# Transposing the expert activations on TensorE instead of in 32x32 blocks on VectorE and ScalarE

## Chip, cores and metric

The kernel runs on one core of one Trainium2 chip. The metric is the device time in microseconds (us) of one execution, as the median of several runs. Before the change it is 1713.38 us (3 runs, 1713.11 to 1713.8).

## What is computed

The input is 4 x 1024 tokens of 256 features in fp32. Two residual blocks follow each other. The first is a selective scan (a state-space layer), the second a mixture of 8 experts with a shared expert, each with layer norms around it:

```
x = x + layernorm(scan_layer(layernorm(x)))
h = layernorm(x)
top_p, top_i = softmax(top_k(h @ gate_w, 2))          # 2 of 8 experts for each token
g = h @ Wg[e];  u = h @ Wu[e]                         # 256 -> 704, for each chosen expert e
d = (silu(g) * u) @ Wd[e]                             # 704 -> 256
x = x + layernorm(sum(top_p * d) + shared_expert(h))
```

The change touches only the two lines of `g`, `u` and `d`: the product `silu(g) * u` has tokens on the partitions, and the last matmul needs its 704 inner features there.

## The kernel before

**Two stages.** A scan stage (up to about 1122 us of the trace) computes the first block, the router and the shared expert in 8 chunks of 512 tokens. While it runs, it writes each token twice, grouped by expert, into `expert_in_scratch` in HBM. An expert stage then works through `NT` = 71 tiles of 128 such rows, each tile with one expert. A tail then sums, norms and writes out. The change lies in the expert stage alone.

**A tile.** Tile t is gathered by GpSimd (POOL) from `expert_in_scratch` into `xt` (L1365, four buffers). TensorE turns it (L1235, two 128x128 transposes into bank `bX`), ScalarE copies the result to `xtT` (L1413). TensorE multiplies by Wg (`pe_gate`, into the two banks `bG`, named bA in the trace) and by Wu (`pe_up`, into the two banks `bU`, named bH), both through L1213, as 4 matmuls of 352 columns each. An fp32 matmul stands as two records in the trace. ScalarE takes silu of the first (L1407, into `sgm`), VectorE multiplies the two (L1431, into `hm`, named arena_t).

**The turn of `hm`.** `dve_turn` transposes 32x32 blocks on VectorE: one instruction in place over the blocks of the last two quarters of each 128 (L1261), then 8 instructions from `hm` to `hT` that put the first two quarters in their partitions (L1267). `act_place` on ScalarE copies the other two quarters to their partitions, 8 copies (L1277). Then `pe_down` (L1244) multiplies the 6 slices of `hT` by Wd into one of two banks `bD`, 6 matmuls of 256 columns, 12 records. VectorE scales the result by the router's weight into `yt` (L1439), and POOL adds it to `sum_scratch` with an indirect DMA (L1371).

**Order.** Each engine runs its own program; semaphores join them. TensorE's order in `pe_tiles` is: gate(t), up(t), turn-in(t+1), down(t-1). VectorE's is: the two small instructions of the router's weight (`dve_gate`), multiply(t), turn(t), scale(t-1). ScalarE's is: place(t-1), silu(t), copy of the turned input (t+1). POOL gathers tile t+2 and then scatters tile t-1; the gather waits until three of the scatters before it (up to tile t-2) are complete, and each scatter until the one before it is. The SyncE queue (SP) loads `x1s` from HBM in 8 transfers of 512 KB after the 8th down (L1340).

**The end.** After the last down, the last scatter must be complete before SP loads `sum_scratch` back and the last layer norm runs.

Of the kernel before, what the change touches and what calls it, by code (L numbers as in the profile page):

```python
# [9 lines left out]
ALU = mybir.AluOpType  # L10
# [3 lines left out]
P = 128  # L14
DM = 256
# [5 lines left out]
FI = 704  # L21
# [5 lines left out]
KD = DM // P  # L27
# [7 lines left out]
EW = 2 * KD * FI + (FI + P - 1) // P * DM  # L35
# [3 lines left out]
FIT = [(t * P, min(P, FI - t * P)) for t in range((FI + P - 1) // P)]  # L39
# [25 lines left out]
THIRD = (0, 1, 2, 2)  # L65
AHEAD_ACT, AHEAD_POOL, AHEAD_ROW = NA - 1, 3, 12
NR = NB = 4
NF, NX, BLK = len(FIT), 4, 32
UT = 4
NU = NTOK // P // UT  # L70

# [71 lines left out]
def program(nc, sem, sb, top, x_rows, out_rows, norm_w, in_proj_w, conv_w, dt_w, dt_b, A_log, B_w, C_w, D_skip,  # L143
            out_proj_w, gate_w, Wg, Wu, Wd, Sg, Su, Sd, b_d, x1_d, sh_d, xs_d):
    def bank(name):
        return top.enter_context(nc.psum_tensor(name, [P, 512], F32))

    ident = sb("ident", [P, P])
# [8 lines left out]
    arena = sb("arena", [P, E * EW])  # L157
# [33 lines left out]
    hm = take(2, FI)  # L191
    yt = take(2, DM)
# [74 lines left out]
    bA = [bank(f"bA{i}") for i in range(NA)]  # L267
    bH = [bank(f"bH{i}") for i in range(NH)]
    bY = bank("bY")
    A = [bank(f"A{i}") for i in range(NQ)]  # L270
# [911 lines left out]

    hT = sb("hT", [P, 2, NF, P])
    gt = sb("gt", [P, 2])
    bX, bG, bU, bD = A[0], bA, bH, [A[1], A[2]]

    s_wt = sem("s_wt")
    s_in = [sem(f"s_in{i}") for i in range(NX)]
    s_tx = sem("s_tx"); s_kx = sem("s_kx"); s_g = sem("s_g"); s_gu = sem("s_gu"); s_si = sem("s_si"); s_h = sem("s_h")
    s_hb = sem("s_hb"); s_th = sem("s_th"); s_pl = sem("s_pl"); s_dn = sem("s_dn"); s_yt = sem("s_yt"); s_ys = sem("s_ys")  # L1190


    acc = arena[:, 0:NU * UT * DM].rearrange("p (u j d) -> p u j d", u=NU, j=UT)
# [13 lines left out]
    def pe_expert(e, t):  # L1207
        return e.value_load(tab[0:1, 0, t:t + 1], min_val=0, max_val=E - 1)

    def pe_inner(e, ex, t, o, banks, s_):  # L1210
        for f in range(2):
            for k in range(KD):
                i = e.matmul(banks[f][:, 0:FH], xtT[:, t % 2, k, :], arena[:, bass.ds(ex * EW + (o + k * FI + f * FH), FH)],  # L1213
                             start=(k == 0), stop=(k == KD - 1))
        i.then_inc(s_, 1)

    def pe_gate(e, t, ex):
        e.wait_ge(s_wt, ex * 80 + 80)
        e.nop(nofuse=True)
        e.wait_ge(s_kx, t + 1)  # L1220
        if t:
            e.wait_ge(s_si, t)
        pe_inner(e, ex, t, 0, bG, s_g)

    def pe_up(e, t, ex):
        if t:
            e.wait_ge(s_h, t)
        pe_inner(e, ex, t, KD * FI, bU, s_gu)

    def pe_turn_in(e, t):  # L1230
        e.wait_ge(s_in[t % NX], 16 * (t // NX + 1))
        if t:
            e.wait_ge(s_kx, t)
        for k in range(KD):
            i = e.transpose(bX[:, k * P:(k + 1) * P], xt[:, t % NX, k * P:(k + 1) * P], ident[:])  # L1235
        i.then_inc(s_tx, 1)

    def pe_down(e, t, ex):
        e.wait_ge(s_th, t + 1)
        e.wait_ge(s_pl, t + 1)  # L1240
        if t >= 2:
            e.wait_ge(s_yt, t - 1)
        for q in range(NF):
            i = e.matmul(bD[t % 2][:, 0:DM], hT[:, t % 2, q, :], arena[:, bass.ds(ex * EW + (2 * KD * FI + q * DM), DM)],  # L1244
                         start=(q == 0), stop=(q == NF - 1))
        i.then_inc(s_dn, 1)

    def blocks(t, q, a):
        n = (FI // BLK - q + P // BLK - 1) // (P // BLK)
        return (hT[q * BLK:(q + 1) * BLK, t % 2, 0:n, a * BLK:(a + 1) * BLK],
                hm[a * BLK:(a + 1) * BLK, t % 2, :].rearrange("p (b i) -> p b i", i=BLK)[:, q::P // BLK, :])

    def dve_turn(e, t):
        e.wait_ge(s_h, t + 1)
        n = FI // P
        h = hm[:, t % 2, 0:n * P].rearrange("p (f q) -> p f q", q=P)[:, :, 2 * BLK:P]  # L1260
        e.transpose(h, h).then_inc(s_hb, 1)  # L1261
        if t >= 2:
            e.wait_ge(s_dn, t - 1)
        for q in (0, 1):
            for a in range(P // BLK):
                out, in_ = blocks(t, q, a)
                i = e.transpose(out, in_)  # L1267
        i.then_inc(s_th, 1)

    def act_place(e, t):  # L1270
        e.wait_ge(s_hb, t + 1)
        if t >= 2:
            e.wait_ge(s_dn, t - 1)
        for q in (2, 3):
            for a in range(P // BLK):
                out, in_ = blocks(t, q, a)
                i = e.copy(out, in_)  # L1277
        i.then_inc(s_pl, 1)

    def dve_gate(e, t):
        x_ = xt[:, t % NX, :]
        g = gt[:, t % 2:t % 2 + 1]
        e.wait_ge(s_in[t % NX], 16 * (t // NX + 1))
        if t >= 2:
            e.wait_ge(s_yt, t - 1)
        e.tensor_scalar(g, x_[:, I1:I1 + 1], te[:, t:t + 1], x_[:, P1:P1 + 1], ALU.is_equal, ALU.mult).then_inc(s_gm, 1)
        e.wait_ge(s_gm, t + 1)
        e.tensor_tensor(g, g, x_[:, P2:P2 + 1], ALU.max).then_inc(s_gt, 1)  # L1290
# [31 lines left out]
    def act_root(e, u):  # L1322
        e.wait_ge(s_va, u + 1)
        e.activation(rr[:, u, :], va3[:, u, :], ACT.Ln).then_inc(s_rl, 1)
        e.wait_ge(s_rl, u + 1)
        e.activation(rr[:, u, :], rr[:, u, :], ACT.Exp, scale=-0.5).then_inc(s_rr, 1)

    def act_norm(e, u):
        e.wait_ge(s_nm, u + 1)
        for q in range(UT):  # L1330
            e.activation(acc[:, u, q, :], acc[:, u, q, :], ACT.Identity, scale=rr[:, u, q:q + 1], bias=nm[:, u, q:q + 1]).then_inc(s_no3, 1)
# [44 lines left out]
    def pe_tiles(e):  # L1376
        for b in range(NQ):
            e.wait_ge(free[b], max(n for i, n in PLACE.values() if i == b))
        e.wait_ge(s_tab, 1)
        pe_turn_in(e, 0)  # L1380
        ex = None
        for t in range(NT + 1):
            last = ex
            if t < NT:
                ex = pe_expert(e, t)
                if t:
                    last = pe_expert(e, t - 1)
                pe_gate(e, t, ex)
            elif t:
                last = pe_expert(e, t - 1)  # L1390
            if t < NT:
                pe_up(e, t, ex)
            if t + 1 < NT:
                pe_turn_in(e, t + 1)
            if t:
                pe_down(e, t - 1, last)

    def act_tiles(e):
        for t in range(-1, NT + 1):
            if t >= 1:  # L1400
                act_place(e, t - 1)
            if 0 <= t < NT:
                e.wait_ge(s_g, t + 1)
                if t >= 2:
                    e.wait_ge(s_h, t - 1)
                for f in range(2):
                    i = e.activation(sgm[:, t % 2, f * FH:(f + 1) * FH], bG[f][:, 0:FH], ACT.Silu)  # L1407
                i.then_inc(s_si, 1)
            if t + 1 < NT:
                e.wait_ge(s_tx, t + 2)  # L1410
                if t + 1 >= 2:
                    e.wait_ge(s_gu, t)
                e.copy(xtT[:, (t + 1) % 2, :, :].rearrange("p k q -> p (k q)"), bX[:, 0:KD * P]).then_inc(s_kx, 1)  # L1413
        e.preload_act_table_set(LOGEXP)
        for u in range(NU + 1):
            if u < NU:
                act_root(e, u)
            if u:
                act_norm(e, u - 1)

    def dve_tiles(e):
        for t in range(NT + 1):
            if t < NT:
                dve_gate(e, t)
            if t < NT:
                e.wait_ge(s_si, t + 1)
                e.wait_ge(s_gu, t + 1)
                if t >= 2:
                    e.wait_ge(s_pl, t - 1)
                for f in range(2):  # L1430
                    i = e.tensor_tensor(hm[:, t % 2, f * FH:(f + 1) * FH], sgm[:, t % 2, f * FH:(f + 1) * FH], bU[f][:, 0:FH], ALU.mult)  # L1431
                i.then_inc(s_h, 1)
                dve_turn(e, t)
            if t:
                e.wait_ge(s_dn, t)
                if t >= 3:
                    e.wait_ge(s_ys, 16 * (t - 2))
                e.wait_ge(s_gt, t)
                e.tensor_scalar(yt[:, (t - 1) % 2, :], bD[(t - 1) % 2][:, 0:DM], gt[:, (t - 1) % 2:(t - 1) % 2 + 1], None, ALU.mult).then_inc(s_yt, 1)  # L1439
        for u in range(NU + 2):  # L1440
            if u < NU:
                dve_stats(e, u)
            if u >= 2:
                dve_out(e, u - 2)
# [13 lines left out]
    @block.scalar  # L1458
    def _(e):
        act_scan(e)  # L1460
        act_tiles(e)

    @block.tensor
    def _(e):
        pe_scan(e)
        pe_tiles(e)

    @block.vector
    def _(e):
        dve_scans(e)  # L1470
        dve_tiles(e)
# [23 lines left out]
```

## Time and profile before

| what | value |
|---|---|
| median of 3 runs | 1713.38 us |
| the profiled execution's own time | 1713.8 us |
| its span, first to last instruction | 1712.0 us |
| around the span | 1.8 us |
| mean granted clock of TensorE | 0.956 of full |
| TensorE matmuls busy | 1500.3 us, 88% |
| VectorE busy | 1353.0 us, 79% |
| ScalarE busy | 1000.6 us, 58% |
| GpSimd busy | 1043.6 us, 61% |

Busy shares are averages over both stages. A record of a TensorE matmul lasts longer than its place in the stream, so the step from one start to the next is what it costs in a dense run. The granted clock is a share of full speed: 1.0 is 2.4 GHz, 0.5 is 1.2 GHz.

### The profile page before, as it was taken

To read this page: it belongs to the slowest core of one execution; us is meant where nothing else is said; L and a number is where in the kernel's file an instruction comes from. 1 tells how busy PE (TensorE), PEld (TensorE's weight loads), DVE (VectorE), ACT (ScalarE), POOL (GpSimd) and SP (SyncE) were. 2 spreads that over 40 slices of the span, in tenths; PEclk is the share of its full clock that TensorE was granted. 3 is DMA by queue.
4 is the path that set the end of the run, shared out by engine and by line. 5 is a ranking of instruction groups with operands and counts; after the bars stand their busy time and mean duration, and the time that the engine had idled before them with its cause. 6 is when DMAs were issued, how large, how long until landed. Compare 5 with 4: busy or idle time off the path is not lost.

```text
span 1712.0 us, 23925 instructions
## 1 busy us (share of the span) xinstructions
PE 1500.3 (88%) x6642; PEld 996.5 (58%) x6642; DVE 1353.0 (79%) x2425; ACT 1000.6 (58%) x1977; POOL 1043.6 (61%) x1233
## 2 busy tenths in 40 slices
PE   5888699899999998998998668699999999999990
PEld 2355455555655655745655555467677777777760
DVE  2199999899999899999899998256576676676665
ACT  3456667667668668659668564334454454454454
POOL 0478869979979879879889886312222322322224
PEclk9889899999999999999999968799999999999995
DMA  3011111311211221221211752523322222222216
GB/s 114 32 50 38 50 43 51 108 46 51 81 62 38 82 56 38 85 59 36 83 51 44 232 166 73 169 51 75 91 38 35 37 37 36 36 38 36 37 30 202
DMA packets 84398, 116.23 MB, mean 68 GB/s; under 512 B 11120, under 2 KB 58576, under 8 KB 84272
## 3 DMA queue, kind: packets, MB, share of 16 engines
q1 hardware_dynamic: 63344, 82.94, 16.0%
q0 software_dynamic: 16704, 27.57, 8.3%
q10 hardware_dynamic: 4224, 4.19, 0.7%
q8 instruction: 60, 0.98, 0.2%
q14 instruction: 66, 0.54, 0.1%
HBM read 81.05 MB, written 33.10 MB: 67 GB/s over the span
## 4 chain that ended last, share of the span: by engine, by line
PE 33%; POOL 6%; DVE 5%; issue 5%; ACT 2%; DMA 1%; SPq 0%; POOLq 0%; DVEq 0%; ACTq 0%
PE A L1244 10%; PE bA L1213 10%; PE bH L1213 10%; POOL arena L1018 4%; DVE arena L861 2%; DVE arena_t L878 1%; PE A L1235 1%; POOL expert_in_scratch L1006 1%; PE A L521 1%; DMA arena_t<-expert_in_scratch 0%; PE bH L591 0%; DMA sum_scratch<-arena_t 0%; DVE arena L878 0%; PE A L554 0%; DVE hT L1267 0%
## 5 line engine op out<-in xcount | busy, mean ns | idle before, releaser
L1018 POOL TENSOR_TENSOR arena<-arena 128x512 f32<-128x512 f32 x512 | 643.9, 1274 | 101.7 <-DVE arena L861 99.3
L735 ACT ACTIVATE bA<-arena,a_neg 128x512 f32<-128x512 f32 x512 | 352.1, 691 | 258.8 <-DVE arena L861 242.2
L591 PEld LDWEIGHTS bH<-ident,arena 128*128 128x128 f32 x2048 | 247.3, 146 | 303.0 <-DVE arena L861 139.3
L591 PE MATMUL bH<-ident,arena 128*128 128x128 f32 x2048 | 326.3, 287 | 93.9 <-DVE arena L861 72.9
L861 DVE TENSOR_TENSOR_SCAN arena<-bA,arena 128x512 f32<-128x512 f32 x256 | 305.7, 1210 | 63.6 <-ACT bA L735 48.8
L861 DVE TENSOR_TENSOR_SCAN arena<-bA,hl,arena 128x512 f32<-128x512 f32 x256 | 321.5, 1271 | 3.8 <-ACT bA L735 2.0
L1277 ACT COPY hT<-arena_t 32x160 f32<-32x160 f32 x568 | 182.5, 321 | 77.3 <-DVE arena_t L1261 71.6
L1267 DVE STREAM_TRANSPOSE hT<-arena_t 32x192 f32<-32x192 f32 x568 | 205.9, 363 | 6.6
L1371 POOL DMA_INDIRECT sum_scratch<-arena_t x71 | 113.5, 1598 | 148.6 <-issue 119.6
L1244 PE MATMUL A<-arena,hT 128*128 x852 | 197.5, 382 | 2.1 <-DVE hT L1267 2.1
L1365 POOL DMA_DIRECT2D arena_t<-expert_in_scratch x71 | 40.6, 573 | 257.5 <-issue 257.5
L1431 DVE TENSOR_TENSOR arena_t<-arena_t,bH 128x352 f32<-128x352 f32 x142 | 67.6, 518 | 151.1 <-PE bH L1213 151.1
L1213 PE MATMUL bA<-arena,arena_t 128*128 x568 | 181.5, 463 | 1.4 <-ACT arena_t L1413 1.4
L1213 PE MATMUL bH<-arena,arena_t 128*128 x568 | 179.6, 459 | 0.0
L1244 PEld LDWEIGHTS A<-arena,hT 128*128 128x128 f32 x852 | 157.6, 192 | 21.5 <-issue 2.5
L1213 PEld LDWEIGHTS bH<-arena,arena_t 128*128 128x128 f32 x568 | 107.9, 190 | 60.1
L1213 PEld LDWEIGHTS bA<-arena,arena_t 128*128 128x128 f32 x568 | 108.6, 192 | 51.3 <-issue 3.3
L878 DVE SCALAR_TENSOR_TENSOR arena<-bH,bc,arena 128x512 f32<-128x512 f32 x180 | 131.3, 729 | 5.7 <-PE bH L591 5.2
L878 DVE SCALAR_TENSOR_TENSOR arena_t<-bH,bc,arena_t 128x512 f32<-128x512 f32 x180 | 131.2, 729 | 3.8 <-PE bH L591 3.2
L472 PE MATMUL A<-arena 128*128 128x512 f32 x256 | 123.0, 593 | 0.0
L1413 ACT COPY arena_t<-A 128x256 f32<-128x256 f32 x71 | 26.5, 373 | 128.4 <-PE A L1235 128.4
L1407 ACT ACTIVATE arena_t<-bA 128x352 f32<-128x352 f32 x142 | 58.1, 461 | 72.6 <-PE bA L1213 72.6
(191 smaller groups left out, 2042.0 us busy)
## 6 DMA issues: line engine op xcount, KB each, us to landing
arena<-b_scratch SPq DMA_DIRECT2D x128, 256.0 KB, 3.2
arena_t<-expert_in_scratch POOLq DMA_DIRECT2D x71, 132.0 KB, 2.4
arena<-in_L_ffn_Wg_dram SPq DMA_DIRECT2D x8, 704.0 KB
arena<-in_L_ffn_Wu_dram SPq DMA_DIRECT2D x8, 704.0 KB
arena<-in_L_ffn_Wd_dram SPq DMA_DIRECT2D x8, 640.0 KB
arena<-in_L_attn_x_dram SPq DMA_DIRECT2D x8, 512.0 KB, 5.1
arena_x<-in_L_attn_x_dram SPq DMA_DIRECT2D x8, 512.0 KB, 5.1
x_scratch<-arena_x SPq DMA_DIRECT2D x8, 512.0 KB, 3.2
```

The lines of the kernel that those rows point to most:

```text
L472: i = e.matmul(at(b, c)[:], w_tap[:, d, q, :], xin[:, d, q:q + CH], start=(q == 0), stop=(q == TAPS - 1))
L591: i = e.transpose(bH[g % NH][:, q * P:(q + 1) * P], hh[:, (n - 1) % 2, q, d * P:(d + 1) * P], ident[:])
L735: e.activation(bA[g % NA][:], dt[c % 2][:, d, :], ACT.Exp, scale=a_neg[:, d, n:n + 1]).then_inc(s_a, 1)
L861: e.tensor_tensor_scan(hh[:, n % 2, d, :], bA[g % NA][:], bb[:, k % NB, :], hl[:, n, d:d + 1] if c % 2 else 0.0, ALU.mult, ALU.add).then_i ...
L878: e.scalar_tensor_tensor(out=yy[:, d, :], in0=bH[g % NH][:], scalar=cm, in1=yy[:, d, :], op0=ALU.mult, op1=ALU.add).then_inc(s_y, 1)
L1018: e.tensor_tensor(bb[:, k % NB, :], u[c % 2][:, d, :], br[:, n % NR, :], ALU.mult).then_inc(s_bb, 1)
L1213: i = e.matmul(banks[f][:, 0:FH], xtT[:, t % 2, k, :], arena[:, bass.ds(ex * EW + (o + k * FI + f * FH), FH)], start=(k == 0), stop=(k == ...
L1244: i = e.matmul(bD[t % 2][:, 0:DM], hT[:, t % 2, q, :], arena[:, bass.ds(ex * EW + (2 * KD * FI + q * DM), DM)], start=(q == 0), stop=(q == ...
L1267: i = e.transpose(out, in_)
L1277: i = e.copy(out, in_)
L1371: e.indirect_dma_start(out=sh_d, out_offset=bass.IndirectOffsetOnAxis(ap=xt[:].bitcast(U32)[:, (t - 1) % NX, TOK:TOK + 1], axis=0), in_=yt ...
L1431: i = e.tensor_tensor(hm[:, t % 2, f * FH:(f + 1) * FH], sgm[:, t % 2, f * FH:(f + 1) * FH], bU[f][:, 0:FH], ALU.mult)
```

## The change

The block transposes (`dve_turn`) and the placing copies (`act_place`) are removed. A new `pe_turn_h` has TensorE transpose the 6 slices of `hm`, the first four into bank `bHA` (bY in the trace, 512 columns), the last two into `bHB` (A[1]; the last slice is 64 wide). ScalarE copies the first bank to `hT` in one instruction of 128x512, VectorE the second in two. TensorE's order becomes: gate(t), turn of h(t-1), up(t), turn-in(t+1), down(t-1). `bHB` takes one of the two banks of `bD`, so down(t-1) now waits until VectorE has scaled tile t-2. In the semaphores `s_ka` and `s_kb` (the two copies done) take the place of `s_pl` and `s_hb`, and `s_th` now comes from TensorE.

```diff
--- before.py
+++ after.py
@@ -65,7 +65,7 @@
 THIRD = (0, 1, 2, 2)
 AHEAD_ACT, AHEAD_POOL, AHEAD_ROW = NA - 1, 3, 12
 NR = NB = 4
-NF, NX, BLK = len(FIT), 4, 32
+NF, NB4, NX = len(FIT), 4, 4
 UT = 4
 NU = NTOK // P // UT
 
@@ -1182,12 +1182,12 @@
 
     hT = sb("hT", [P, 2, NF, P])
     gt = sb("gt", [P, 2])
-    bX, bG, bU, bD = A[0], bA, bH, [A[1], A[2]]
+    bX, bG, bU, bHA, bHB, bD = A[0], bA, bH, bY, A[1], A[2]
 
     s_wt = sem("s_wt")
     s_in = [sem(f"s_in{i}") for i in range(NX)]
     s_tx = sem("s_tx"); s_kx = sem("s_kx"); s_g = sem("s_g"); s_gu = sem("s_gu"); s_si = sem("s_si"); s_h = sem("s_h")
-    s_hb = sem("s_hb"); s_th = sem("s_th"); s_pl = sem("s_pl"); s_dn = sem("s_dn"); s_yt = sem("s_yt"); s_ys = sem("s_ys")
+    s_th = sem("s_th"); s_ka = sem("s_ka"); s_kb = sem("s_kb"); s_dn = sem("s_dn"); s_yt = sem("s_yt"); s_ys = sem("s_ys")
 
 
     acc = arena[:, 0:NU * UT * DM].rearrange("p (u j d) -> p u j d", u=NU, j=UT)
@@ -1227,6 +1227,16 @@
             e.wait_ge(s_h, t)
         pe_inner(e, ex, t, KD * FI, bU, s_gu)
 
+    def pe_turn_h(e, t):
+        e.wait_ge(s_h, t + 1)
+        if t:
+            e.wait_ge(s_ka, t)
+            e.wait_ge(s_kb, t)
+        for q, (i0, n) in enumerate(FIT):
+            b, o = (bHA, q) if q < NB4 else (bHB, q - NB4)
+            i = e.transpose(b[0:n, o * P:(o + 1) * P], hm[:, t % 2, i0:i0 + n], ident[:])
+        i.then_inc(s_th, 1)
+
     def pe_turn_in(e, t):
         e.wait_ge(s_in[t % NX], 16 * (t // NX + 1))
         if t:
@@ -1236,46 +1246,14 @@
         i.then_inc(s_tx, 1)
 
     def pe_down(e, t, ex):
-        e.wait_ge(s_th, t + 1)
-        e.wait_ge(s_pl, t + 1)
-        if t >= 2:
-            e.wait_ge(s_yt, t - 1)
+        e.wait_ge(s_ka, t + 1)
+        e.wait_ge(s_kb, t + 1)
+        if t:
+            e.wait_ge(s_yt, t)
         for q in range(NF):
-            i = e.matmul(bD[t % 2][:, 0:DM], hT[:, t % 2, q, :], arena[:, bass.ds(ex * EW + (2 * KD * FI + q * DM), DM)],
+            i = e.matmul(bD[:, 0:DM], hT[:, t % 2, q, :], arena[:, bass.ds(ex * EW + (2 * KD * FI + q * DM), DM)],
                          start=(q == 0), stop=(q == NF - 1))
         i.then_inc(s_dn, 1)
-
-
-
-
-
-    def blocks(t, q, a):
-        n = (FI // BLK - q + P // BLK - 1) // (P // BLK)
-        return (hT[q * BLK:(q + 1) * BLK, t % 2, 0:n, a * BLK:(a + 1) * BLK],
-                hm[a * BLK:(a + 1) * BLK, t % 2, :].rearrange("p (b i) -> p b i", i=BLK)[:, q::P // BLK, :])
-
-    def dve_turn(e, t):
-        e.wait_ge(s_h, t + 1)
-        n = FI // P
-        h = hm[:, t % 2, 0:n * P].rearrange("p (f q) -> p f q", q=P)[:, :, 2 * BLK:P]
-        e.transpose(h, h).then_inc(s_hb, 1)
-        if t >= 2:
-            e.wait_ge(s_dn, t - 1)
-        for q in (0, 1):
-            for a in range(P // BLK):
-                out, in_ = blocks(t, q, a)
-                i = e.transpose(out, in_)
-        i.then_inc(s_th, 1)
-
-    def act_place(e, t):
-        e.wait_ge(s_hb, t + 1)
-        if t >= 2:
-            e.wait_ge(s_dn, t - 1)
-        for q in (2, 3):
-            for a in range(P // BLK):
-                out, in_ = blocks(t, q, a)
-                i = e.copy(out, in_)
-        i.then_inc(s_pl, 1)
 
 
 
@@ -1388,6 +1366,8 @@
                 pe_gate(e, t, ex)
             elif t:
                 last = pe_expert(e, t - 1)
+            if t:
+                pe_turn_h(e, t - 1)
             if t < NT:
                 pe_up(e, t, ex)
             if t + 1 < NT:
@@ -1397,8 +1377,6 @@
 
     def act_tiles(e):
         for t in range(-1, NT + 1):
-            if t >= 1:
-                act_place(e, t - 1)
             if 0 <= t < NT:
                 e.wait_ge(s_g, t + 1)
                 if t >= 2:
@@ -1406,6 +1384,11 @@
                 for f in range(2):
                     i = e.activation(sgm[:, t % 2, f * FH:(f + 1) * FH], bG[f][:, 0:FH], ACT.Silu)
                 i.then_inc(s_si, 1)
+            if t >= 1:
+                e.wait_ge(s_th, t)
+                if t >= 3:
+                    e.wait_ge(s_dn, t - 2)
+                e.copy(hT[:, (t - 1) % 2, 0:NB4, :].rearrange("p k q -> p (k q)"), bHA[:]).then_inc(s_ka, 1)
             if t + 1 < NT:
                 e.wait_ge(s_tx, t + 2)
                 if t + 1 >= 2:
@@ -1422,21 +1405,28 @@
         for t in range(NT + 1):
             if t < NT:
                 dve_gate(e, t)
+            if t:
+                e.wait_ge(s_th, t)
+                if t >= 3:
+                    e.wait_ge(s_dn, t - 2)
+                for q in range(NB4, NF):
+                    n = FIT[q][1]
+                    i = e.tensor_copy(hT[0:n, (t - 1) % 2, q, :], bHB[0:n, (q - NB4) * P:(q - NB4 + 1) * P])
+                i.then_inc(s_kb, 1)
             if t < NT:
                 e.wait_ge(s_si, t + 1)
                 e.wait_ge(s_gu, t + 1)
                 if t >= 2:
-                    e.wait_ge(s_pl, t - 1)
+                    e.wait_ge(s_th, t - 1)
                 for f in range(2):
                     i = e.tensor_tensor(hm[:, t % 2, f * FH:(f + 1) * FH], sgm[:, t % 2, f * FH:(f + 1) * FH], bU[f][:, 0:FH], ALU.mult)
                 i.then_inc(s_h, 1)
-                dve_turn(e, t)
             if t:
                 e.wait_ge(s_dn, t)
                 if t >= 3:
                     e.wait_ge(s_ys, 16 * (t - 2))
                 e.wait_ge(s_gt, t)
-                e.tensor_scalar(yt[:, (t - 1) % 2, :], bD[(t - 1) % 2][:, 0:DM], gt[:, (t - 1) % 2:(t - 1) % 2 + 1], None, ALU.mult).then_inc(s_yt, 1)
+                e.tensor_scalar(yt[:, (t - 1) % 2, :], bD[:, 0:DM], gt[:, (t - 1) % 2:(t - 1) % 2 + 1], None, ALU.mult).then_inc(s_yt, 1)
         for u in range(NU + 2):
             if u < NU:
                 dve_stats(e, u)
```

## Rows read from the trace of the kernel before

**Rows 1.** The page: busy us, share of the span, instructions of each engine.

```profile
PE 1500.3 (88%) x6642; PEld 996.5 (58%) x6642; DVE 1353.0 (79%) x2425; ACT 1000.6 (58%) x1977; POOL 1043.6 (61%) x1233
```

**Rows 2.** Busy time by stretch: us; engines' busy us; granted clock; DMA share; GB/s.

```profile
500.00:700.00 200.00, 182.02 (x895) 112.98 (x894) 189.02 (x269) 145.35 (x241) 178.93 (x221) 0.99 0.20 58
1400.00:1600.00 200.00, 200.00 (x796) 145.65 (x795) 139.06 (x374) 100.38 (x294) 57.07 (x53) 1.00 0.23 36
```

**Rows 3.** Timeline of one tile's period: start us, us, engine, line, output<-inputs.

```profile
1400.38 3.00 DVE L1267 STREAM_TRANSPOSE hT<-arena_t 32x192 f32<-32x192 f32 x8
...
1401.51 2.53 PE L1213 MATMUL bA<-arena,arena_t 128*128 x8
1402.15 0.58 POOL L1365 DMA_DIRECT2D arena_t<-expert_in_scratch  x1 [3.44 <-issue]
...
1403.88 2.53 PE L1213 MATMUL bH<-arena,arena_t 128*128 x8
...
1404.08 0.82 ACT L1407 ACTIVATE arena_t<-bA 128x352 f32<-128x352 f32 x2 [0.94 <-PE bA L1213]
...
1404.66 1.60 POOL L1371 DMA_INDIRECT sum_scratch<-arena_t  x1 [1.93 <-issue]
1406.24 0.38 PE L1235 MATMUL A<-ident,arena_t 128*128 128x128 f32 x2
1406.46 2.76 PE L1244 MATMUL A<-arena,hT 128*128 x12
1406.50 0.95 DVE L1431 TENSOR_TENSOR arena_t<-arena_t,bH 128x352 f32<-128x352 f32 x2 [2.04 <-PE bH L1213]
...
1409.06 2.53 PE L1213 MATMUL bA<-arena,arena_t 128*128 x8
```

**Rows 4.** Groups of instructions: what moves or serves as a price; busy us, mean ns.

```profile
L1277 ACT COPY hT<-arena_t 32x160 f32<-32x160 f32 x568 | 182.5, 321 | 77.3 <-DVE arena_t L1261 71.6
...
L637 ACT COPY arena<-A 128x512 f32<-128x512 f32 x32 | 18.0, 581 | 10.6 <-PE A L452 10.6
...
L1439 DVE TENSOR_SCALAR arena_t<-A,gt 128x256 f32<-128x256 f32 x71 | 34.3, 484 | 8.9 <-PE A L1244 6.6
```

**Rows 5.** Timeline of TensorE in the scan stage, with transposes between matmuls.

```profile
599.89 0.57 PEld L591 LDWEIGHTS bH<-ident,arena 128*128 128x128 f32 x4
...
600.11 0.60 PE L591 MATMUL bH<-ident,arena 128*128 128x128 f32 x4
...
600.54 1.03 PE L521 MATMUL A<-arena_t 128*128 128x256 f32 x4
```

**Rows 6.** Timeline around the 8 transfers of L1340.

```profile
1191.22 2.53 PE L1213 MATMUL bA<-arena,arena_t 128*128 x8
1191.48 7.45 SPq L1340 DMA_DIRECT2D arena_x<-x_scratch  x8
...
1194.37 1.60 POOL L1371 DMA_INDIRECT sum_scratch<-arena_t  x1 [1.81 <-issue]
...
1202.99 0.58 POOL L1365 DMA_DIRECT2D arena_t<-expert_in_scratch  x1 [7.02 <-issue]
...
1208.31 0.44 PE L1235 MATMUL A<-ident,arena_t 128*128 128x128 f32 x2 [3.83 <-DMA arena_t<-expert_in_scratch]
...
1212.91 2.53 PE L1213 MATMUL bA<-arena,arena_t 128*128 x8
```

**Rows 7.** Timeline of the last tile, from up(70) to the last scatter.

```profile
1660.38 2.53 PE L1213 MATMUL bH<-arena,arena_t 128*128 x8
...
1667.45 0.48 DVE L1439 TENSOR_SCALAR arena_t<-A,gt 128x256 f32<-128x256 f32 x1
1667.57 2.85 PE L1244 MATMUL A<-arena,hT 128*128 x12 [2.07 <-DVE hT L1267]
1668.66 1.54 POOL L1371 DMA_INDIRECT sum_scratch<-arena_t  x1 [5.93 <-DVE arena_t L1439]
...
1673.09 1.55 POOL L1371 DMA_INDIRECT sum_scratch<-arena_t  x1 [2.88 <-DMA sum_scratch<-arena_t]
```

## The prediction

> **What bounds the kernel now.** I read the page's totals first: TensorE's matmuls are busy for 88% of the span, VectorE for 79% [rows 1]. These are means over two different stages, so I took the busy time by stretch next. In 200 us of the expert stage TensorE is busy for 200.0, VectorE for 139.1, ScalarE for 100.4 [rows 2]. There the change takes work from two engines with room to spare and gives some to the one without any.
>
> A busy TensorE need not be a dense one, so the timeline of one tile came third [rows 3]. Gate starts at 1401.51, up 2.37 us later at 1403.88, turn-in 2.36 later at 1406.24, down 0.22 later at 1406.46, the next gate 2.60 later at 1409.06. The steps sum to 7.55, and no row of TensorE has a wait behind it. Its steps fit the columns: a record of 352 columns steps by 0.296 us, one of 256 by 0.216, a transpose by 0.11.
>
> Does a wait set this pace all the same? The last VectorE part of `hT` ends at 1403.38, and down, its reader, starts at 1406.46: 3.1 us early. The multiply ends at 1407.45, after up's banks were full. Nothing that TensorE waits for is late in the steady stage. The exceptions are two places: the stretch of SP's 8 transfers, where a gather comes late [rows 6], and the last tile, where down waits 2.07 us for the turn [rows 7].
>
> **Removed.** From VectorE 8 transposes in 3.00 us for each tile, and the one in place ahead of them [rows 3]; from ScalarE 8 copies of 0.321 us each [rows 4]. Worth in the steady stage: nothing, as TensorE's stream covers them. Worth at the end and in the stretch of the transfers: below.
>
> **Added on TensorE.** Six transposes for each tile. Nearest rows: in the scan stage 4 transposes go from 600.11 to 600.54, 0.43 us with the change to another kind of matmul included, 0.108 each; turn-in's two take 0.22, 0.11 each [rows 3, 5]. The moving operand is the 128-column identity in all six, also in the slice that is 64 wide, so I price all at 0.108: 0.65 us a tile. The lower bound for a step is 0.1075, the upper the load of its weights: 4 loads in 0.57, 0.143 each [rows 5], which would make 0.86. I take the lower, since that row has the loads and the dense steps together. The 0.27 to 0.38 us that a record lasts is its latency and not its step.
>
> In 70 of the iterations this stands in the dense stream between gate and up: 70 x 0.65 = **+45.5 us**. The new period is 2.37 + 0.65 + 2.36 + 0.22 + 2.60 = 8.20 us.
>
> **The new waits in the steady stage** (times from the gate's start, in the new period):
> - The turn of h(t-1) needs its multiply. That ends 1.2 us after up does [rows 3], at 6.6 of the period before; the turn comes at 8.2 + 2.4 = 10.6. Cover 4.0 us.
> - Down needs ScalarE's copy. Transposes are complete at about 3.2; ScalarE is in silu from 2.57 to 3.39 [rows 3]; the copy of 128x512 from PSUM took 0.58 [rows 4], so it ends at 4.0. Down starts at 5.6. Cover 1.6 us. VectorE's two copies are smaller than the 256-column operation of 0.48 [rows 4]; at that price each they end at 4.2. Cover 1.4.
> - Queued behind ScalarE's copy is the copy of the next turned input, which can't start before turn-in at 5.4; behind VectorE's copies is multiply(t), which can't start before up ends at 5.4. Neither is delayed.
> - Down's bank needs tile t-2 scaled. The down before ended at 8.20, the scaling is done 0.7 later; the bank is wanted at 5.6. Cover 4.9.
> - `pe_up` also stands behind the turn now. Its weights and `xtT` have been there since the gate.
> Any of these costs its excess over the cover 70 times, if the cover goes. All are priced at nothing.
>
> **The stretch of the transfers.** Three periods take 1212.91 - 1191.22 = 21.69 us in place of two of 7.55: 6.6 us lost, 3.8 of them a wait for a gather [rows 6]. The chain is: scatter issued at 1194.37, complete only when the next gather is issued at 1202.99, that gather late for turn-in at 1208.31. In a quiet period the scatter goes at 3.15 after the gate's start and the gather behind it 5.0 later, 4.1 before turn-in wants it [rows 3]. In the changed kernel VectorE scales right after down and not behind its turn: done at 0.7, scatter at about 1.5, gather at 6.6, turn-in of that tile at 8.2 + 5.4 = 13.6. The gather has 7.0 us where it had 4.1. During the transfers: scatter at 1.5, 8.6 until the gather as in the row, 5.3 more until turn-in can run as in the row: 15.4 against 13.6. That leaves some 2 us, plus a part of the half-clock stretch behind it. I count 2.6 lost in place of 6.6: **-4.0 us**, bounds 0 (the same queueing whatever the order) and -6.6 (all hidden).
>
> **The last tile.** From the start of up(70), 1660.38 [rows 7]: before, scaling(69) stands behind the turn at +7.07, its scatter goes at +8.28, the last scatter 4.43 later at +12.71, as it waits for the one before. After: down(69) runs from +2.4 to +5.1, scaling(69) to +5.7, its scatter at +6.4, and the last can go at +10.8. The other path: TensorE turns tile 70 from +5.0 to +5.8, copy until +6.4, down from +6.5 to +9.4, scaled at +9.9, scatter ready at +10.6. The later of the two is +10.8: **-1.9 us**. Here the turn is on the path, and the shorter work on VectorE and ScalarE is what pays.
>
> **Sum.** Against the profiled execution's own 1713.8: +45.5 - 4.0 - 1.9 = 1753.4. The median of the runs is 0.4 lower, so I say **1753 us**, 2.3% slower.
>
> **Rivals.**
> 1. *The transposes step by their weight loads, or the two changes of kind leave bubbles.* For: a load lasts 0.143 against a step of 0.108 [rows 5], and six follow each other where the row has four. Against: the same row. 0.86 x 70 = 60.2, and with the stall as before: 1713.4 + 60.2 - 1.9 = 1772; with only a bubble of 0.1 a tile 1753 + 7 = 1760. Chance 0.1.
> 2. *The copies come late for down.* The point from which it decides is 1.4 us of delay after the transposes. If the later of the copies ended 2.4 us later than priced, which is 1 us a tile beyond the cover it would be 1753 + 70 = 1823. Nothing in the rows is that slow. Chance 0.02.
> 3. *The other sign: the handover from VectorE and ScalarE to TensorE paces the tile, and the six transposes fall in gaps.* It would need TensorE to wait 0.65 us a tile. Then the gains at the two exceptions stay alone: 1713.4 - 6.6 - 1.9 = 1705. Against: steps that fit the columns with nothing left and `hT` 3.1 us early [rows 3]. Chance 0.02.
> 4. *The clock falls.* The granted clock is 1.00 here and 0.99 in a stretch of the scan stage [rows 2], which has four transposes between its matmuls [rows 5], 0.43 us beside a group of 1.03. The expert stage would have 8 x 0.108 = 0.86 in 8.2, a smaller share. Were half the clock granted all through, each tile would double: +8.2 x 70 = 574 us, 2330 in all. Chance 0.01. The Trainium skill (TensorE: Matmul & The Clock Gate, part 4) says that transposes do not count as a busy array for the clock, a rule that speaks against this change. The clock of 0.99 beside so many transposes says that it doesn't decide here.
>
> Forecast 0.85, of which the stretch of the transfers takes most of the spread: 1713.4 + 45.5 - 1.9 with -6.6 or 0 gives 1750 to 1757. With steps of 0.1075 and small seams on both sides, and part of rival 1, the range is **1748 to 1763**. Within 0.2% of before (3.4 us, about what a measurement of this kernel can tell from no change) lies no case: 0.01. Faster, rival 3: 0.02. Slower: 0.97.
>
> **What would show it.** Right: the period of a tile is 8.20 in the timeline, six transposes of `hm` in 0.65 between gate and up, no wait ahead of down or up; VectorE's busy time in 200 us of the stage falls from 139 to less than half of it; the loss around the transfers shrinks to 2 or 3 us; the last two scatters 4.4 apart and 1.9 us nearer to the start of up(70). Wrong: a period of 8.4 (loads set the step), a wait of down for `hT`, a granted clock below 0.95 in the stage, or a period still near 7.55.

## The result and the profile after

The changed kernel takes 1755.22 us (median of 4 runs, 1754.18 to 1758.54) against 1713.48 us for the kernel before (4 runs). The ratio is 1.0245, with a 95% interval of 1.0232 to 1.0257: 41.7 us slower. The forecast was 1753.

The page of the changed kernel, total busy time:

```profile
PE 1538.8 (88%) x7068; PEld 1036.1 (59%) x7068; DVE 1149.9 (66%) x1928; ACT 852.6 (49%) x1480; POOL 1046.2 (60%) x1233
```

426 more records stand on TensorE, 6 for each of 71 tiles. VectorE has lost 203 us of work and ScalarE 148 us [rows 1], and the kernel is slower: neither of them was what the tiles waited for.

The same 200 us of the expert stage by stretch, in the columns of [rows 2]:

```profile
1400.00:1600.00 200.00, 200.00 (x880) 148.69 (x879) 56.81 (x170) 41.40 (x99) 53.42 (x49) 1.00 0.21 34
```

TensorE is full as before and its clock is granted in full; VectorE falls from 139 to 57 us.

The timeline of one tile after, to set beside [rows 3] (start us, us, engine, line):

```profile
1399.62 1.60 POOL L1349 DMA_INDIRECT sum_scratch<-arena_t  x1 [2.56 <-issue]
...
1400.54 0.60 PE L1237 MATMUL bY<-ident,arena_t 128*128 128x128 f32 x4
...
1400.97 0.38 PE L1237 MATMUL A<-ident,arena_t 128*128 128x128 f32 x2
...
1401.19 2.53 PE L1213 MATMUL bH<-arena,arena_t 128*128 x8
1401.39 0.48 DVE L1414 COPY hT<-A 128x128 f32<-128x128 f32 x2 [1.96 <-PE A L1237]
1401.44 0.59 ACT L1391 COPY hT<-bY 128x512 f32<-128x512 f32 x1
...
1403.78 2.76 PE L1254 MATMUL A<-arena,hT 128*128 x12
...
1406.37 2.53 PE L1213 MATMUL bA<-arena,arena_t 128*128 x8
1406.57 0.48 DVE L1429 TENSOR_SCALAR arena_t<-A,gt 128x256 f32<-128x256 f32 x1 [1.45 <-PE A L1254]
...
1408.74 0.60 PE L1237 MATMUL bY<-ident,arena_t 128*128 128x128 f32 x4
```

The turn starts at 1400.54 and up at 1401.19: 0.65 us for six transposes. From one turn to the next is 8.20 us, where the period was 7.55 [rows 3]. ScalarE's copy ends at 1402.03, down starts at 1403.78, and no wait stands in TensorE's rows.

Around the transfers, to set beside [rows 6]:

```profile
1189.16 7.41 SPq L1318 DMA_DIRECT2D arena_x<-x_scratch  x8
...
1190.36 1.60 POOL L1349 DMA_INDIRECT sum_scratch<-arena_t  x1 [2.48 <-issue]
...
1197.10 2.53 PE L1213 MATMUL bA<-arena,arena_t 128*128 x8
1199.78 0.58 POOL L1343 DMA_DIRECT2D arena_t<-expert_in_scratch  x1 [7.82 <-issue]
...
1204.93 0.44 PE L1245 MATMUL A<-ident,arena_t 128*128 128x128 f32 x2 [2.28 <-DMA arena_t<-expert_in_scratch]
1205.21 4.48 PE L1254 MATMUL A<-arena,hT 128*128 x12
...
1209.49 2.57 PE L1213 MATMUL bA<-arena,arena_t 128*128 x8
```

One period is longer, 12.39 in place of 8.20: 4.2 us lost, where the kernel before lost 6.6. Turn-in was due at 1202.48 (gate, turn and up behind 1197.10) and is 2.45 late; the down behind it takes 4.28 us to the next gate in place of 2.60: behind its first four records the step is some 0.43 us in place of 0.22, the lower clock level. The granted clock from 1205.2 to 1209.4 is 0.61 on average.

The last tile, to set beside [rows 7]:

```profile
1696.45 2.53 PE L1213 MATMUL bH<-arena,arena_t 128*128 x8
...
1702.83 1.54 POOL L1349 DMA_INDIRECT sum_scratch<-arena_t  x1 [6.38 <-DVE arena_t L1429]
...
1703.00 2.85 PE L1254 MATMUL A<-arena,hT 128*128 x12 [0.78 <-ACT hT L1391]
...
1707.35 1.55 POOL L1349 DMA_INDIRECT sum_scratch<-arena_t  x1 [2.98 <-DMA sum_scratch<-arena_t]
```

The last scatter goes 10.90 us after up(70) began, in place of 12.71: 1.8 us won.

**The account.** From gate(1) to the last scatter: before 1130.77 to 1673.09, 542.32 us; after 1123.19 to 1707.35, 584.16 us; 41.8 more. It is made of 70 turns of 0.65 (+45.5), the stretch of the transfers (-2.4) and the last tile (-1.8), 41.3; the remaining 0.5 is spread over the stage. It agrees with the 41.7 of the medians. The profiled execution of the changed kernel is a short one by luck, 1749.59 us, with a span only 35.5 longer: its gate(1) starts 7.6 us earlier. That lies ahead of the first turn of `hm`, so it is outside the change. Gate(0) and gate(1) of the kernel before, and then of the changed kernel:

```profile
1123.31 4.32 PE L1213 MATMUL bA<-arena,arena_t 128*128 x8 [0.82 <-ACT arena_t L1413]
1127.47 2.53 PE L1213 MATMUL bH<-arena,arena_t 128*128 x8
...
1130.77 2.63 PE L1213 MATMUL bA<-arena,arena_t 128*128 x8 [0.55 <-ACT arena_t L1413]
```

```profile
1117.42 2.63 PE L1213 MATMUL bA<-arena,arena_t 128*128 x8 [0.73 <-ACT arena_t L1396]
1119.89 2.53 PE L1213 MATMUL bH<-arena,arena_t 128*128 x8
...
1123.19 2.63 PE L1213 MATMUL bA<-arena,arena_t 128*128 x8 [0.55 <-ACT arena_t L1396]
```

The same gate(0) lasts 4.32 in one execution and 2.63 in the other: the granted clock over it was 0.58 in the first and 1.00 in the second. The other 5.9 us had come together before gate(0), 3.3 of them in the first 100 us of the trace. The 28 runs of the kernel before beside the first eight experiments reach from 1707.8 to 1716.7 us. A single profiled span is no measure of the change; the stretch from gate(1) on is.

### The profile page after: what moved, and what is told of

Its sections match the earlier page's. It is cut to its first block, busy times and chain, and to the rows that moved or that the text cites. A ratio compares the mean times of both kernels' runs of the same rounds, so it can differ in the third digit from the quotient of the medians.

```text
span 1747.5 us, 23922 instructions
## 1 busy us (share of the span) xinstructions
PE 1538.8 (88%) x7068; PEld 1036.1 (59%) x7068; DVE 1149.9 (66%) x1928; ACT 852.6 (49%) x1480; POOL 1046.2 (60%) x1233
## 4 chain that ended last, share of the span: by engine, by line
PE 36%; POOL 7%; DVE 4%; issue 4%; ACT 2%; DMA 1%; POOLq 0%; DVEq 0%; ACTq 0%; SPq 0%
PE A L1254 10%; PE bA L1213 9%; PE bH L1213 9%; POOL arena L1018 4%; DVE arena L861 2%; PE bY L1237 2%; DVE arena_t L878 1%; PE A L1245 1%; DMA sum_scratch<-arena_t 1%; PE A L1237 1%; POOL expert_in_scratch L1006 1%; PE A L554 1%; PE A L563 1%; PE bH L591 0%; PE A L576 0%
## 5 line engine op out<-in xcount | busy, mean ns | idle before, releaser
L1213 PEld LDWEIGHTS bH<-arena,arena_t 128*128 128x128 f32 x568 | 102.5, 190 | 45.3
L1414 DVE COPY hT<-A 128x128 f32<-128x128 f32 (+1 forms) x142 | 34.1, 282 | 138.3 <-PE A L1237 138.3
L1429 DVE TENSOR_SCALAR arena_t<-A,gt 128x256 f32<-128x256 f32 x71 | 34.3, 483 | 133.1 <-PE A L1254 133.1
L754 ACT ACTIVATE hs<-bH,bc 128x512 f32<-128x512 f32 x128 | 87.4, 683 | 22.6 <-PE bH L591 20.7
```

Of the source, the lines that this page charges most:

```text
L754: e.activation(hs[:, q % 2, :], bH[(c * SLOTS + k) % NH][:], ACT.Identity, scale=bc[cs % 2][:, 0, NS + q % NS:NS + q % NS + 1]).then_inc(s ...
```

## Experiments

Ratios are to the kernel before, run beside each. Its median was 1709.2 us beside the first four runs, 1713.43 beside the next four, 1709.42 beside the last one, so figures in us are taken as differences to it: the changed kernel stands at +41.7. The changed kernel was not run again beside the experiments, so a difference to it carries the intervals of both, some 3 us. Where that is too wide, the stretch from gate(1) to the last scatter is compared in the traces.

**The price of a transpose: each one twice.**

```diff
-        for q, (i0, n) in enumerate(FIT):
+        for q, (i0, n) in list(enumerate(FIT)) * 2:
```

> The changed kernel with each of the six transposes issued twice, one set behind the other, into the same banks. My theory (a transpose costs its step of 0.108 us in a dense stream, and nothing hides it): the period grows by another 0.65 us to 8.85, and the time by 70 x 0.65 + 0.65 = 46 us over the changed kernel, to about 1801. If weight loads set the step once many transposes follow each other (0.143 each): 12 x 0.143 = 1.72 between gate and up, period 9.27, about 1830. If the first six owed their price to the change between kinds of matmul and not to themselves: clearly less than 46.

Measured: 1796.73 us, ratio 1.0508 (1.0488 to 1.0528), +87.5, which is 45.8 over the changed kernel. That this is the predicted 46 is in part luck: in the traces the stretch from gate(1) to the last scatter is 42.9 us longer, as the period grows by 0.66 us, from 8.20 to 8.86, but the transfers cost 0.8 us in place of 4.2. The price is read from the period. TensorE's timeline:

```profile
1404.94 0.60 PE L1237 MATMUL bY<-ident,arena_t 128*128 128x128 f32 x4
1405.38 0.38 PE L1237 MATMUL A<-ident,arena_t 128*128 128x128 f32 x2
1405.60 0.60 PE L1237 MATMUL bY<-ident,arena_t 128*128 128x128 f32 x4
1406.04 0.38 PE L1237 MATMUL A<-ident,arena_t 128*128 128x128 f32 x2
1406.25 2.53 PE L1213 MATMUL bH<-arena,arena_t 128*128 x8
```

Twelve transposes take 1.31 us, 0.109 each. The rows of single records (0.27 us and more) and of weight loads (0.14) are not the price; the step is. That refutes the rival of the loads for up to twelve in a row. The granted clock of 200 us of this run:

```profile
1400.00:1600.00 200.00, 200.00 (x948) 152.59 (x947) 53.56 (x159) 39.55 (x90) 49.57 (x46) 1.00 0.19 31
```

**All of the change but five of six transposes.**

```diff
-        for q, (i0, n) in enumerate(FIT):
+        for q, (i0, n) in list(enumerate(FIT))[0:1]:
```

> The changed kernel with one of the six transposes left (slice 0); the other five are left out, so ScalarE and VectorE copy what their banks held. All copies, waits, banks and the order stay. My theory: 5 x 0.108 x 70 = 38 us less than the changed kernel, plus about 0.5 at the last tile, so about 1717; measured against the kernel before that is one transpose (7.6) less the gains around the transfers and at the end. If the new waits, the shared bank or the move of the turn cost something too, the time stays above 1720. If taking the work from VectorE and ScalarE is worth more than the two exceptions, it falls below 1713.

The kernel leaves out five transposes, so down multiplies what the banks held before. Measured: 1715.83 us, ratio 1.0035 (1.0025 to 1.0045), +6.6 or 35 us less than the changed kernel. A gate starts at 1400.00 and the next at 1407.66, a period of 7.66:

```profile
1400.00 2.53 PE L1213 MATMUL bA<-arena,arena_t 128*128 x8
1402.37 0.27 PE L1237 MATMUL bY<-ident,arena_t 128*128 128x128 f32 x1
1402.48 2.53 PE L1213 MATMUL bH<-arena,arena_t 128*128 x8
...
1405.07 2.75 PE L1254 MATMUL A<-arena,hT 128*128 x12
1407.66 2.53 PE L1213 MATMUL bA<-arena,arena_t 128*128 x8
```

That is the old 7.55 and one transpose of 0.11. So the copies, the shared bank, the new waits and the order cost nothing in the steady stage, and 2.9 us less of VectorE's and 2.1 us less of ScalarE's work a tile (from their busy time in 200 us) win nothing there. The total is about 3 us above my figure; 0.9 of them is the stretch of the transfers, where this run lost 5.1 us and the changed kernel 4.2, the rest is within the interval.

**Where the turn stands.**

```diff
-            if t:
-                pe_turn_h(e, t - 1)
             if t < NT:
                 pe_up(e, t, ex)
             if t + 1 < NT:
                 pe_turn_in(e, t + 1)
             if t:
+                pe_turn_h(e, t - 1)
                 pe_down(e, t - 1, last)
```

> The changed kernel with the turn of h(t-1) moved on TensorE from between gate and up to right ahead of down(t-1). Same instructions. My theory (the copies are hidden only because up and turn-in stand between the turn and down): down waits for the transposes' end (0.17), ScalarE's copy (0.59) and two semaphores, about 0.85 us a tile; 70 x 0.85 = 60 us more than the changed kernel, about 1815, period 9.05. ScalarE's copy of the turned input is queued ahead or behind and could add up to 0.4 us a tile. The rival (the place of the turn makes no difference, its price is its columns alone): 1755.

Measured: 1824.27 us, ratio 1.0666 (1.0646 to 1.0686), +115.1, 73 us over the changed kernel, period 9.24. The timeline:

```profile
1403.19 0.60 PE L1237 MATMUL bY<-ident,arena_t 128*128 128x128 f32 x4
1403.62 0.38 PE L1237 MATMUL A<-ident,arena_t 128*128 128x128 f32 x2
1404.04 0.59 ACT L1390 COPY hT<-bY 128x512 f32<-128x512 f32 x1 [2.42 <-PE A L1237]
...
1404.52 0.38 ACT L1395 COPY arena_t<-A 128x256 f32<-128x256 f32 x1
1404.78 2.85 PE L1254 MATMUL A<-arena,hT 128*128 x12 [0.78 <-ACT hT L1390]
```

The mechanism is as expected, the size a fifth larger: 0.94 us from the end of the turn's steps (1403.84) to down, and 0.1 more until down's first records step at full rate again. The change would have cost 115 us with the turn in the obvious place, ahead of its reader; between gate and up the copies are free.

**How much cover the copy has.** Ten copies of 128x8 to a spare tile, ahead of ScalarE's copy:

```diff
+                for r_ in range(10):
+                    e.copy(spare[:, r_, :], bHA[:, 0:8])
                 e.copy(hT[:, (t - 1) % 2, 0:NB4, :].rearrange("p k q -> p (k q)"), bHA[:]).then_inc(s_ka, 1)
```

> The changed kernel with ten small copies (128x8) put on ScalarE ahead of its copy of the turned h, to delay that copy. They write to a spare tile and change nothing else. ScalarE's small operations take about 0.2 us each, so the delay is 1.2 to 2.0 us. My theory: the cover of the copy is 1.6 us (it ends 4.0 us after the gate's start, down starts at 5.6), so a delay of 1.2 costs nothing and one of 2.0 costs 0.4 x 70 = 28 us; the loss in each period is the delay seen in the trace less 1.6. A rival in which the copies are already on the path: the whole delay is lost, 85 to 140 us.

Measured: 1752.44 us, ratio 1.0253 (1.0229 to 1.0277), +43.2, no different from the changed kernel; the period stayed 8.20. The ten took only 0.80 us together, as they start 0.06 us apart, far below the 0.2 that one lasts alone, so the delay of 0.7 us didn't reach the limit. It excludes that the copy is on the path, and doesn't say where the cover ends. Hence thirty of them, 128x2:

> The changed kernel with thirty small copies (128x2) on ScalarE ahead of its copy of the turned h, where the run with ten (128x8) delayed the copy's end by 0.7 us and cost nothing in the period. The ten took 0.8 us, so thirty should take 2.3 to 2.4 us and delay the end by about 2.3. My theory (cover of 1.6 us between the copy's end and down): 0.6 to 0.7 us lost in each of 70 tiles, period 8.8 to 8.9, 42 to 49 us over the changed kernel, ratio to the kernel before about 1.051. If the copy of the turned input, queued behind on ScalarE, is the first to be late, the gate shows the wait and not down. If other slack covers it (the cover is larger than I think): period 8.20.

Measured: 1784.32 us, ratio 1.0437 (1.042 to 1.0454), +74.9, 33 us over the changed kernel, period 8.66:

```profile
1402.24 2.85 PE L1255 MATMUL A<-arena,hT 128*128 x12 [0.20 <-ACT hT L1394]
1404.93 2.53 PE L1214 MATMUL bA<-arena,arena_t 128*128 x8
...
1408.20 2.05 ACT L1393 COPY spare<-bY 128x2 f32<-128x2 f32 x30
1409.81 0.93 ACT L1394 COPY hT<-bY 128x512 f32<-128x512 f32 x1
```

The copy now ends at 1410.74, 5.81 us after its gate; in the changed kernel it was 3.86 (gate at 1398.17, one period ahead of 1406.37). A delay of 1.95, and not the 2.3 that I expected of thirty, costs 0.46 a tile, below the expected 0.6 to 0.7: the cover is 1.5 us, 0.1 less than predicted. 70 x 0.46 = 32 nearly equals the whole difference, and that is luck too: in the traces the stretch of the transfers cost 2.9 us less than in the changed kernel, and the last tile, which has no cover, some 4 us more.

**The transfers spread, in both kernels.**

```diff
-        e.wait_ge(s_dn, E)
         for u in range(NU):
+            e.wait_ge(s_dn, E + 6 * u)
             e.dma_start(x1s[:, u, :, :], unit_rows(x1_d, u)).then_inc(s_x1u, 16)
```

> The kernel before with the 8 transfers of x1s no longer issued together: each waits for 6 more tiles than the one before it. My theory (6.6 us of TensorE's time are lost because gathers and scatters queue behind the 4 MB): 6.6 us less than the kernel before, about 1707, and no wait of TensorE for a gather in the steady stage. If single transfers still delay a gather by more than its slack of 1.5 us: less is won, down to nothing.

Measured: 1707.13 us, ratio 0.9963 (0.995 to 0.9977), 6.3 us less than before. Every period from gate(2) on is 7.55 and no wait for a gather is left.

> The same edit in the changed kernel. The changed kernel's trace shows one wait of 2.3 us for a gather and a down at half the clock behind it, 4.2 us lost in all. My theory: 4.2 us less than the changed kernel, about 1751. The difference to the gain of the same edit in the kernel before (6.6) is what the change itself saved there: 2.4 us. If the change saved the full 4 us that I predicted, the gain here is only 2.6; if it saved nothing, 6.6.

Measured: 1752.4 us, ratio 1.0228 (1.0214 to 1.0242), +39.0, 2.7 us under the changed kernel. The trace shows the 4.2 us gone, every period 8.20; the medians alone can't tell 2.7 from 4.2, as the intervals are 2 us wide either way. What decides the size of the change's own gain there is the periods: 6.6 us lost before, 4.2 after.

**Is the earlier scatter the cause of that gain?** VectorE's scaling moved ahead of its turn in the kernel before:

```diff
-                dve_turn(e, t)
             if t:
                 e.wait_ge(s_dn, t)
...
                 e.tensor_scalar(yt[:, (t - 1) % 2, :], bD[(t - 1) % 2][:, 0:DM], gt[:, (t - 1) % 2:(t - 1) % 2 + 1], None, ALU.mult).then_inc(s_yt, 1)
+            if t < NT:
+                dve_turn(e, t)
```

> The kernel before with VectorE's scaling of tile t-1 moved ahead of its turn of tile t; the turn then starts when down(t-1) has ended. It tests whether the earlier scatter, which the change brings as a side effect, is what shortens the stretch of the transfers. hT is then ready at about 0.6 us before down wants it, so the steady period should stay 7.55. The stretch loses 4.2 in place of 6.6 us, the last tile is 0.7 us later: about 1711.7, 1.7 us less than before. If the 0.6 us is not enough, each tile pays the excess: 0.5 us of it would be +35. If the earlier scatter is not the cause: 1714.

Measured: 1714.63 us, ratio 1.0009 (1.0000 to 1.0018), +1.2. The scatter is earlier as meant, and it doesn't help:

```profile
1191.74 8.03 SPq L1340 DMA_DIRECT2D arena_x<-x_scratch  x8
...
1192.94 1.60 POOL L1371 DMA_INDIRECT sum_scratch<-arena_t  x1 [1.80 <-issue]
...
1202.24 0.58 POOL L1365 DMA_DIRECT2D arena_t<-expert_in_scratch  x1 [7.70 <-issue]
...
1208.36 0.44 PE L1235 MATMUL A<-ident,arena_t 128*128 128x128 f32 x2 [4.44 <-DMA arena_t<-expert_in_scratch]
...
1212.96 2.53 PE L1213 MATMUL bA<-arena,arena_t 128*128 x8
```

The scatter goes 1.2 us after the first transfer in place of 2.9, the gather 10.5 in place of 11.5, and yet turn-in runs 16.6 us after it, where it was 16.8 [rows 6]. The gather issued 1.0 us earlier was back only 0.2 us earlier. 6.4 us are lost in place of 6.6. The last tile pays as well: down(70) waits 4.0 us for the turn, which now stands behind the scaling, and the last scatter is 2.2 us later than before; I had priced 0.7 and left out that most of down runs at half the clock after such a wait (granted clock 0.62 over it). My explanation of the gain around the transfers fell with this run.

**The two gains without the price.** The kernel before with the transfers spread and the last tile alone turned by TensorE, into two banks free by then:

```diff
+    def pe_turn_last(e, t):
+        e.wait_ge(s_h, t + 1)
+        e.wait_ge(s_kx, NT)
+        for q, (i0, n) in enumerate(FIT):
+            b, o = (bY, q) if q < 4 else (bX, q - 4)
+            i = e.transpose(b[0:n, o * P:(o + 1) * P], hm[:, t % 2, i0:i0 + n], ident[:])
+        i.then_inc(s_te2, 1)
```

> A kernel that takes the two gains without the price: the kernel before with the transfers spread, and with TensorE transposing the last tile alone (into banks that are free by then; VectorE and ScalarE turn the other 70 as before). 6.6 us from the spread, and at the last tile the scaling of tile 69 no longer stands behind a turn of 3.5 us: 1.8 us. About 1705. If the gain at the last tile needs the shorter work in every tile, it stays at 1707.

Measured: 1706.03 us, ratio 0.9955 (0.9941 to 0.9968), 7.4 us less than before. Its tail:

```profile
1660.16 1.54 POOL L1390 DMA_INDIRECT sum_scratch<-arena_t  x1 [4.02 <-DVE arena_t L1466]
...
1660.34 2.85 PE L1258 MATMUL A<-arena,hT 128*128 x12 [0.78 <-ACT hT L1288]
1663.22 0.48 DVE L1466 TENSOR_SCALAR arena_t<-A,gt 128x256 f32<-128x256 f32 x1 [3.15 <-PE A L1258]
1664.65 1.55 POOL L1390 DMA_INDIRECT sum_scratch<-arena_t  x1 [2.95 <-DMA sum_scratch<-arena_t]
```

From gate(70), 1651.42, to the last scatter are 13.23 us; with the spread alone it was 15.09. These 1.86 us are the gain of the last tile, seen in the trace; the medians of the two runs, 1.1 us apart, are too close to prove it. The kernel beats both.

## Why the prediction was right, and the step that missed

**TensorE bounds the expert stage, and what is taken from VectorE and ScalarE is worth nothing there: right.** The period is the old one and the transposes, with one (7.66), six (8.20) and twelve (8.86).

**+45.5 us for 70 turns at 0.65: right.** 0.65 in the trace, and another 0.66 a tile when the turn is doubled. The row of transposes between matmuls in the scan stage [rows 5] gave the price to within 0.002 us. The duration of one record would have given 6 x 0.273 x 70 = 115 us. The Trainium skill (TensorE: Matmul & The Clock Gate, part 4) gives about 275 ns for a 128x128 transpose in one kernel's context, there in bf16; this trace has the same number in fp32, 0.273 us, as the length of a record, and shows that in a dense stream it is no price. Whoever sums that figure gets this term two and a half times too large.

**The clock: right.** Granted 1.00 with eight transposes a tile and with fourteen. The rule of the Trainium skill (the same page and part), that transposes do not count as a busy array for the clock, changed nothing at these shares of the stream; no run here has transposes alone.

**The covers: right.** 1.5 us for ScalarE's copy where 1.6 was predicted. With the cover taken away (the turn ahead of down) the price is 1.04 us a tile.

**The last tile, -1.9: right,** -1.8, by the path named: the scaling of tile 69 no longer stands behind a turn of 3.5 us, and its scatter goes at +6.38 (predicted +6.4).

**The stretch of the transfers, -4.0: mis-sized, and for a wrong reason.** It measured -2.4. (The prediction speaks of three periods in the kernel before; from 1191.22 to 1212.91 there are two, and its sum of 6.6 holds.) I had counted a loss of 2.6 us after the change; it was 4.2. Turn-in was late by 2.45 us, where the prediction's 15.4 against 13.6 gives 1.8, and the down behind it, mostly at half the clock, cost another 1.7 us, of which I had counted 0.8. And the earlier scatter, on which I put the gain, brought 0.2 us when it was tried alone: in the eight traces with the transfers issued together turn-in could run 15.4 to 16.8 us after their start, with the gather issued 9.8 to 11.5 us after it. What the runs show in its place: turn-in is wanted later, by 0.65 for each of two periods, 1.3 us; the late gather was back 15.8 us after the first transfer in place of 16.8, 1.0 us; together 2.3 of 2.4. The first part is no gain of the change but a delay already paid elsewhere: a slower TensorE waits less. The run with twelve transposes shows it going on: one period of 9.67 in place of 8.86, 0.8 us lost. Why the gather is back 1 us sooner isn't settled. With ten small copies on ScalarE, where the scatter and the period are those of the changed kernel, it was back 16.3 us after the first transfer and 4.5 us were lost, so half of that microsecond is no more than two like traces differ by.

The forecast of 1753 was 2 us too low, and the missing 1.6 us of this term are most of that.

## What to carry to other kernels

Before work is moved to relieve a busy engine, read which engine has no gap in the steady stage: here the relieved engines stood idle for 30% and 50% of it, and the one that took the work had none. Price an instruction by its step in a dense stretch of the same trace and not by the length of its record, and put a producer whose result is evacuated by another engine a whole matmul group ahead of its reader. Where the last tile has no cover, its own version of the step can be the other one: the transposes on TensorE are worth 1.8 us there and cost 0.65 everywhere else.

## What the runs showed of the hardware

- Behind TensorE's waits of 2.28 us (for a gather, changed kernel) and 4.01 us (for `hT`, scaling first) the 12 records of down took 4.48 us in place of 2.76: for seven or eight of them the clock was at 1.2 GHz (granted 0.61 and 0.62 over down). Behind those of 0.78 and 2.07 us at the last tile they took 2.85. Where the clock fell, a wait cost 1.7 us more than its length.
- Small ScalarE copies from PSUM start 0.06 us apart (ten of 128x8) or 0.05 (thirty of 128x2), where the shortest single rows of that engine last about 0.2. They put off the end of the copy behind them by 0.69 and 1.95 us, 0.07 each.
- With eight transfers of 512 KB in flight, a scatter of 128 KB and the gather behind it were through 15.4 to 16.8 us after the first transfer's issue: 16.8 where the scatter went 2.9 us after it, 15.4 to 16.6 where it went 1.2.
